# A vision tower block on one core: attention values computed turned, the bias split later, spare weights ahead of row loads

**Profiler page.** How to read it: one execution, slowest core, us unless ns; L and a number is a source line. 1 busy time by engine, 2 the same in 40 slices (tenths; PEclk the granted TensorE clock), 3 DMA queues, 4 the chain that set the end, 5 groups by cost and what they waited for, 6 DMA issues and landing times.

```text
span 207.0 us, 4202 instructions
## 1 busy us (share of the span) xinstructions
PE 170.0 (82%) x1620; PEld 117.1 (57%) x1620; DVE 106.9 (52%) x345; ACT 55.7 (27%) x137; POOL 68.7 (33%) x94
## 2 busy tenths in 40 slices
PE   2999949856887798569999999499999999976630
PEld 2677525445766687356778877486655555542210
DVE  0038494985557759691001688554527438445050
ACT  2013313355343332455540002602113123110000
POOL 3020576893199998870000000036001011010101
PEclk9999988998899999996999999769999999999696
DMA  6999912509993002999969100002699999999100
GB/s 191 319 417 414 291 38 62 141 15 200 278 418 135 0 0 57 402 434 424 437 275 336 73 2 0 0 29 85 217 413 407 424 416 419 418 416 398 50 6 14
DMA packets 11471, 46.95 MB, mean 227 GB/s; under 512 B 1405, under 2 KB 6527, under 8 KB 8120
## 3 DMA queue, kind: packets, MB, share of 16 engines
q1 hardware_dynamic: 10936, 45.45, 58.1%
q0 software_dynamic: 512, 1.19, 1.6%
HBM read 43.80 MB, written 3.03 MB: 226 GB/s over the span
## 4 chain that ended last, share of the span: by engine, by line
PE 50%; POOL 15%; DVE 14%; DMA 14%; issue 4%; SPq 1%; ACT 0%; POOLq 0%; DVEq 0%
PE bank L762 9%; PE bank L677 8%; PE bank L744 8%; DMA expert_w<-we_in 7%; PE bank L666 7%; DMA expert_w<-v_scratch 5%; PE bank L477 4%; POOL expert_w L1279 4%; PE bank L715 4%; POOL expert_w L1269 3%; PE bank L506 3%; DVE expert_w L837 2%; POOL biasb L1281 2%; DVE scr L867 2%; POOL mid L1286 2%
## 5 line engine op out<-in xcount | busy, mean ns | idle before, releaser
L762 PE MATMUL bank<-expert_w,scr 128*32 128x256 f32 x384 | 24.9, 397 | 3.8 <-DMA expert_w<-we_in 3.8
L1305 POOL DMA_INDIRECT out<-res,eti x6 | 5.9, 987 | 53.9 <-DVE res L1081 53.9
L744 PE MATMUL bank<-expert_w,scr 128*32 128x256 f32 x384 | 22.2, 380 | 1.7 <-DMA expert_w<-we_in 1.7
L1298 POOL DMA_INDIRECT chunk_rows<-pay,rowi x5 | 5.4, 1090 | 46.8 <-DVE rowi L1026 45.5
L762 PEld LDWEIGHTS bank<-expert_w,scr 128*32 128x32 f32 x384 | 12.6, 115 | 14.2 <-DMA expert_w<-we_in 5.2
L1201 ACT ACTIVATE scr<-bank 128x256 f32<-128x256 f32 x24 | 9.2, 383 | 40.4 <-PE bank L744 40.4
L477 PE MATMUL bank<-expert_w 128*128 128x256 f32 (+1 forms) x60 | 16.4, 431 | 3.9 <-DMA expert_w<-tokw_in 3.9
L666 PE MATMUL bank<-nT,expert_w 128*128 128x256 f32 (+1 forms) x64 | 17.9, 436 | 0.0
L677 PE MATMUL bank<-w,scr 128*128 128x256 f32 (+1 forms) x80 | 17.6, 380 | 0.0
L744 PEld LDWEIGHTS bank<-expert_w,scr 128*32 128x32 f32 x384 | 11.5, 110 | 10.3 <-DMA expert_w<-we_in 2.7
L677 PEld LDWEIGHTS bank<-w,scr 128*128 128x128 f32 (+1 forms) x80 | 14.3, 180 | 3.2 <-issue 0.3
(11 more groups left out here) (150 smaller groups left out, 282.3 us busy)
## 6 DMA issues: line engine op xcount, KB each, us to landing
expert_w<-we_in SPq DMA_DIRECT2D x8, 2048.0 KB, 16.2
expert_w<-we_in SPq DMA_DIRECT2D x16, 1024.0 KB, 12.6
expert_w<-xT_in SPq DMA_DIRECT2D x6, 288.0 KB, 4.2
expert_w<-v_scratch SPq DMA_DIRECT2D x3, 360.0 KB
chunk_rows<-pay SPq DMA_DIRECT2D x1, 1032.0 KB, 15.0
scr<-chunk_rows SPq DMA_DIRECT2D x2, 516.0 KB, 4.2
expert_w<-w_in SPq DMA_DIRECT2D x1, 1024.0 KB, 10.9
w<-w_in SPq DMA_DIRECT2D x1, 1024.0 KB, 12.3
```

What stands on the lines that cost most here:

```text
L744: last = pe.matmul(bank[s][g * SL:(g + 1) * SL, 0:FG], xeT[:, r % 2, k, s * SL:(s + 1) * SL], w1_of(e, g, k), start=False, stop=(k == KT - 1))
L762: last = pe.matmul(y[s * SL:(s + 1) * SL, 0:D], ehT[:, r % 2, s, j * SL:(j + 1) * SL], w2_of(place(r, s), j), start=False, stop=(j == FT - 1))
```

**Old kernel.**

| what | us |
|---|---|
| median of 3 runs (lowest to highest) | 209.64 (208.84 to 211.31) |
| profiled execution's own time | 209.01 |
| its span | 207.0 |
| TensorE busy | 170.0 (82%) |
| VectorE busy | 106.9 (52%) |
| ScalarE busy | 55.7 (27%) |
| GpSimd busy | 68.7 (33%) |
| row loads (`xr`) issued | 145.69 |
| first load of spare weights issued | 147.94 |
| last load of spare weights issued, landed | 179.21, 193.60 |

**Reference program.**

```
h = patches(x) @ tok_W                                  # (16, 36, 256)
q, k, v = split((layernorm(h) * g1 + b1) @ Wqkv + bqkv)  # rotary on q and k
attn = softmax(where(causal, -inf, q @ k.T / 4)) @ v
a = h + attn @ Wo + bo
a = a + gelu((layernorm(a) * g2 + b2) @ W1 + c1) @ W2 + c2
h = layernorm(h + a)
e = argmax(h @ Wr + br); gate = softmax(h @ Wr + br)[e]
out = layernorm(h + h + gate * (gelu(h @ eW1[e] + eb1[e]) @ eW2[e] + eb2[e]))
```

**Patch.**

1. The values product is turned. Heads go by two, not three (eight transposes of probabilities per pair, not six; `vb` has 32 columns per group and no column of ones). The values are the stationary operand, the turned probabilities the moving one, and the result comes out with channels on the partitions: per pair 16 products with 36 columns and 8 with 72, all with 32 stationary columns, of which the last 8 sum the probabilities over each head into the same layout. The turn of the outputs and its copy go; VectorE takes one reciprocal and one product over 128 x 144 per pair and writes the projection's operand.
2. GpSimd adds the residuals (`mid`, then `hx`) before it clears, loads and splits the biases; `bias` moves to `scr`. The wait for the split moves from SyncE to VectorE's one-hot rows.
3. SyncE waits for the second load of the values (two copies, not three) before it issues the first experts.
4. VectorE computes the owners' table before it copies the gathered rows; SyncE issues the first two spare weight loads ahead of the row loads, and the second row load after the first two loads of down weights.

```diff
@@ -41,14 +41,12 @@
-HG = 3
-GROUPS = [(o, min(HG, H - o)) for o in range(0, H, HG)]
-VW = HD + 1
+HG = 2
+HP = H // HG
+PW = 2 * SEQ
+VW = HG * HD
-HB = 3 * HG
-OT_AT = 2 * HB * VW
-HO = 2 * HB
...
-        vb = carve(IMGS * HO * VW).rearrange("p (i o c) -> p i o c", i=IMGS, o=HO)
+        vb = carve(IMGS * D).rearrange("p (i g c) -> p i g c", i=IMGS, g=HP)
-        bias = carve(BW)
...
-        nrm = [x2, scr[:, 0:NT * D].rearrange("p (i c) -> p i c", i=NT), pay]
+        scr = sb("scr", [P, 6336 + 576 + 16])
+
+        nrm = [x2, pay, pay]
+        bias = scr[:, 1024:1024 + BW]
...
-            sp.wait_ge(bias_clear, 1)
-            for q in range(3):
-                sp.dma_start(bias[q * SL:q * SL + E, :], eb_d).then_inc(bias_in, 16)
...
@@ -389,10 +381,13 @@
                         sp.dma_start(vrep[SEQ * j:SEQ * (j + 1), lo:hi, :],
                                      v_dram.rearrange("(i k) c -> k i c", k=SEQ)[:, lo:hi, :])\
                             .then_inc(vrep_in[part], 16)
+            sp.wait_ge(vrep_in[1], 16 * HG)
             for e in range(RES):
                 sp.dma_start(we[:, e * EXP_W:(e + 1) * EXP_W], we_d[e]).then_inc(we_in[e], 16)
+            sp.wait_ge(bias_clear, 1)
+            for q in range(3):
+                sp.dma_start(bias[q * SL:q * SL + E, :], eb_d).then_inc(bias_in, 16)
             sp.wait_ge(av_mm, PAIRS)
-            sp.wait_ge(bias_split, 3)
             for e in range(RES, E - 1):
                 sp.dma_start(we[:, e * EXP_W:(e + 1) * EXP_W], we_d[e]).then_inc(we_in[e], 16)
@@ -401,10 +396,7 @@
             n_rounds = rounds_in_use(sp)
-            sp.wait_ge(xs_out, 16 * NT)
             rows_of = xs_dram.rearrange("(r p) d -> p r d", p=P)
-            sp.dma_start(xr[:, 0:RF, :], rows_of[:, 0:RF, :]).then_inc(xr_in[0], 16)
-            sp.dma_start(xr[:, RF:NR, :], rows_of[:, RF:NR, :]).then_inc(xr_in[1], 16)
@@ -423,6 +415,8 @@
             o01 = [owner(k) for k in (0, 1)]
             for k in (0, 1):
                 spare_up(k, o01[k])
+            sp.wait_ge(xs_out, 16 * NT)
+            sp.dma_start(xr[:, 0:RF, :], rows_of[:, 0:RF, :]).then_inc(xr_in[0], 16)
             sp.wait_ge(up_slot[GP - 1], 2)
             o23 = [owner(k) for k in (2, 3)]
             for k in (2, 3):
@@ -430,6 +424,7 @@
             sp.wait_ge(round_mm, 1)
             for k in (0, 1):
                 spare_down(k, o01[k])
+            sp.dma_start(xr[:, RF:NR, :], rows_of[:, RF:NR, :]).then_inc(xr_in[1], 16)
             sp.wait_ge(up_slot[GP - 1], 3)
             o45 = [owner(k) for k in (4, 5)]
             for k in (4, 5):
@@ -578,36 +573,31 @@
                     pe.wait_ge(nT_ready[0], NT)
                     pe.wait_ge(qT_ready, NT)
                     pe.wait_ge(km_ready, NT)
-                for g, (o, nh) in enumerate(GROUPS):
-                    last = pe.transpose(bank45[0:nh * SEQ, g * P:(g + 1) * P],
-                                        prob[:, p % 2, o * SEQ:(o + nh) * SEQ], ident)
+                for g in range(HP):
+                    last = pe.transpose(bank45[0:HG * SEQ, g * P:(g + 1) * P],
+                                        prob[:, p % 2, g * HG * SEQ:(g + 1) * HG * SEQ], ident)
                 last.then_inc(pT_mm, 1)
 
             def values(p):
-
-
+                b = bank[6 + p % 2]
                 pe.wait_ge(pT_ready, p + 1)
-                pe.wait_ge(vb_ready, p + 2)
+                pe.wait_ge(vb_ready, p + 1)
                 if p == 0:
                     pe.wait_ge(vt_ready, NT)
-                if 1 <= p < PAIRS - 1:
-                    pe.wait_ge(on_ready, p)
-                    pe.wait_ge(oT_ready, p)
-                for g, (o, nh) in enumerate(GROUPS):
-                    dst = bank[(4 if p == PAIRS - 1 else 6) + g // 3][:, 0:2 * HB * VW].rearrange("p (i n) -> p i n", i=2)
-                    last = pe.matmul(dst[:, :, (g % 3) * HG * VW:(g % 3 + 1) * HG * VW], pT[0:nh * SEQ, p % 2, g, :],
-                                     vb[0:nh * SEQ, 2 * p:2 * p + 2, o:o + HG, :].rearrange("p i o c -> p i (o c)"),
-                                     start=True, stop=True)
+                if p >= 2:
+                    pe.wait_ge(oT_ready, p - 1)
+                same = cst("vmask")[0:HG * SEQ, 0:VW]
+                for t in range(KT):
+                    for im in range(2):
+                        for g in range(4):
+                            pe.matmul(b[g * VW:(g + 1) * VW, t * PW + im * SEQ:t * PW + (im + 1) * SEQ],
+                                      vb[0:HG * SEQ, 2 * p + im, 4 * t + g, :],
+                                      pT[0:HG * SEQ, p % 2, 4 * t + g, im * SEQ:(im + 1) * SEQ],
+                                      start=True, stop=True)
+                    for g in range(4):
+                        last = pe.matmul(b[g * VW:(g + 1) * VW, (KT + t) * PW:(KT + t + 1) * PW], same,
+                                         pT[0:HG * SEQ, p % 2, 4 * t + g, :], start=True, stop=True)
                 last.then_inc(av_mm, 1)
-
-            def turn_out(p):
-
-                pe.wait_ge(on_ready, p + 1)
-                if p == PAIRS - 1:
-                    pe.wait_ge(oT_ready, p)
-                for k in range(KT):
-                    last = pe.transpose(bank[6 + k][:, OT_AT:OT_AT + P], on[:, p % 2, k * P:(k + 1) * P], ident)
-                last.then_inc(oT_mm, 1)
 
             def out_proj(i):
 
@@ -633,18 +623,14 @@
             for p in range(2, PAIRS):
                 if p >= 3:
                     scores(p)
-                    turn_out(p - 3)
                 turn_probs(p - 1)
                 values(p - 2)
             out_proj(0)
             out_proj(1)
-            turn_out(PAIRS - 3)
             turn_probs(PAIRS - 1)
             values(PAIRS - 2)
+            out_proj(2)
             values(PAIRS - 1)
-            out_proj(2)
-            turn_out(PAIRS - 2)
-            turn_out(PAIRS - 1)
             transpose_tile(1, 0)
             out_proj(3)
             pe.wait_ge(oT_ready, PAIRS)
@@ -912,22 +898,10 @@
             def soft_out(p):
                 v.wait_ge(av_mm, p + 1)
-                if p >= 2:
-                    v.wait_ge(oT_mm, p - 1)
-                o4 = (bank45 if p == PAIRS - 1 else bank67)[:, :].rearrange("p (b n) -> p b n", b=2)[:, :, 0:2 * HB * VW]\
-                    .rearrange("p b (i o c) -> p b i o c", i=2, c=VW)
-                for im in range(2):
-                    r = slice(64 * im, 64 * im + 64)
-                    last = v.reciprocal(rinv[r, p % 2, :].rearrange("p (b h) -> p b h", b=2), o4[r, :, im, :, HD])
-                link(last)
-                for im in range(2):
-                    r = slice(64 * im, 64 * im + 64)
-                    last = v.tensor_tensor(
-                        on[r, p % 2, :].rearrange("p (b o c) -> p b o c", b=2, c=HD), o4[r, :, im, :, 0:HD],
-                        rinv[r, p % 2, :].rearrange("p (b h o) -> p b h o", b=2, o=1)
-                        .broadcast_to((64, 2, HB, HD)), ALU.mult)
-                last.then_inc(on_ready, 1)
-
+                b = bank[6 + p % 2]
+                link(v.reciprocal(rinv[:, p % 2, :], b[:, KT * PW:2 * KT * PW]))
+                v.tensor_tensor(oT[:, :, p * PW:(p + 1) * PW], b[:, 0:KT * PW].rearrange("p (t n) -> p t n", t=KT),
+                                rinv[:, p % 2, :].rearrange("p (t n) -> p t n", t=KT), ALU.mult).then_inc(oT_ready, 1)
@@ -947,6 +921,7 @@
                     add_x2(1)
                 if p >= 2:
                     soft_out(p - 2)
+            v.wait_ge(rows_cleared, 16)
             normalise(1, x2, 0, 2, by_pool=2)
@@ -1004,6 +979,7 @@
                                 cst("slotno")[:, r * P:(r + 1) * P].rearrange("p (o n) -> p o n", o=1)
                                 .broadcast_to((P, hi - lo, P)), ALU.is_equal).then_inc(perm_ready, 1)
 
+            v.wait_ge(bias_split, 3)
             place_rows(0, 0, 2)
@@ -1025,14 +1001,6 @@
 
-            def keep_gathered(r):
-                for k in range(KT):
-                    v.wait_ge(gather_mm, r * KT + k + 1)
-                    v.tensor_copy(xeT[:, r, k, :], bank[6 + k][:, 0:P]).then_inc(gather_ready, 1)
-
-            keep_gathered(0)
-            place_rows(1, 0, 2)
-            place_rows(1, 2, NT)
             link(v.tensor_tensor(cnt[:, 2, :], cnt[:, 3, :], cnt[:, 1, :], ALU.add))
@@ -1043,6 +1011,15 @@
             v.tensor_scalar(metai[:, 0:GP * RD], meta[:, :], float(E - 1), None, ALU.min).then_inc(meta_ready, 1)
             v.tensor_scalar(metai[:, GP * RD:GP * RD + 1], more[:, RD:RD + 1], float(RF), None, ALU.add)\
                 .then_inc(meta_ready, 1)
+
+            def keep_gathered(r):
+                for k in range(KT):
+                    v.wait_ge(gather_mm, r * KT + k + 1)
+                    v.tensor_copy(xeT[:, r, k, :], bank[6 + k][:, 0:P]).then_inc(gather_ready, 1)
+
+            keep_gathered(0)
+            place_rows(1, 0, 2)
+            place_rows(1, 2, NT)
```

(67 more changed lines are left out.)

**Forecast.** The prediction took TensorE's period per image pair, with its waits for VectorE, to bound attention, late GpSimd work to delay x2, and transfers to bind the tail. Sum: 209.6 - 8 (attention) - 1 (tail) = 200.6 us, range 197.5 to 204.5.

**After the run.** The kernel got slower, by 1.4% by the ratio, where I had predicted 200.6 us with a range of 197.5 to 204.5.

A forecast was written before the change was run, and what follows sets the result against it.

The forecast's parts named there:

- The gain in attention: Attention's image pairs on TensorE: a period of 3.1 instead of 4.23 us, over seven periods 8 us gained.
- 14 us of bias work moves behind, into slack: GpSimd, after attention: residual additions go first, so masks and additions finish before TensorE needs them; 14 us of work follows.
- The tail: Experts' rounds at the end: bound by transfers; spare weights leave near 144.8 instead of 147.94 us, which gives 1 us.
- since the row loads' bytes still have to pass: Tail's transfer queues: the reason given for counting only 1 us from issuing the spare weights earlier.
- the queues that I had called full: Tail: transfer queues said to be full from 150 to 190 us, so the loads' start counts.
- small products that don't overlap: Attention's value products: 0.136 us each, 3.3 us a pair, period 5.0 us, time about 214 us; slower given 0.04.

**Why the prediction was wrong.**

**The gain in attention was right.** I had said that a pair of images would cost TensorE 3.1 us in place of 4.23, and that seven periods would give 8 us. The six periods that can be read give 8.1 us, 18.97 in place of 27.09. Two terms inside were off in opposite directions. The 24 value products with 32 stationary columns take 27 ns each, not the 55 that I had allowed. But VectorE's reciprocal over 128 x 144 takes 1.05 us, where the two over 64 x 18 took 0.55, so that its two instructions on the outputs take 1.36 us in place of 1.48, and it now fills the period: at 2.8 us a pair it works without idle time, and TensorE waits 0.3 us and more for what hangs on it, where I had allowed 0.1. That the total came out so close is partly luck, since the six periods hold a slow one of 5.8 us before and a pause of 1.3 us after. The first two tiles of x2 were normalised at 74.0 us instead of 84.4.

**The step that failed is "14 us of bias work moves behind, into slack".** This is the main cause of the outcome. GpSimd had slack there, but VectorE had none: it was on the chain that ends attention, computing inverse roots for the last three tiles of x2 and normalising them. In the changed kernel instructions of 0.16 us took up to 2.45 us, each ending within 0.03 us of the end of a GpSimd instruction of the split, and three normalisations took 5.39 us instead of 1.05. The last statistics were ready 8.5 us earlier than before (80.82 against 89.27 us), but the normalisation that needs them started only 1.8 us earlier (91.28 against 93.06) and ended 2.6 us later (96.67 against 94.11), and the down products of the MLP started at 108.34 us, against 108.36. With nothing changed but a wait that holds the split until those tiles are normalised, the kernel took 205.1 us in place of 214.6 in the same session, 0.978 of before (0.967 to 0.989) in place of 1.021 (1.012 to 1.031): 9 us. The Trainium skill's page "SBUF — State Buffer", section "Who interferes with whom", says that a VectorE instruction with two SBUF inputs contends with a GpSimd instruction that reads SBUF for a pair of ports that the two engines share, that one in a mode that uses both ports contends too, and that the pair is locked exclusively, so that the other engine is blocked and not slowed. By that rule, the trace agrees: an instruction over 3 elements takes 2.45 us beside one of 2.6 us and ends with it, and a proportional slowdown would not give that.

The sign was in the profile before. GpSimd's additions of 0.72 us stood beside the same inverse roots there, and VectorE's three-element instructions took 0.57 and 0.65 us beside them, 0.16 after. I passed over them and did not ask what a longer partner would do. In its old place the split didn't slow VectorE: its two products from PSUM took 0.92 us at 54.2 us, with GpSimd idle, and 0.93 us at 71.2 us, in the middle of the split. What the same 14 us of GpSimd work cost VectorE depended on what stood beside them: nothing beside the attention's instructions, which read PSUM, and the whole gain of attention beside small ones that read and write SBUF alone.

**The tail was forecast as 1 us gained; it lost 3.8.** This is the second step that failed. I had argued that transfers bind it, so that the first spare weight load counts, "since the row loads' bytes still have to pass" in any order. The bytes pass; but round 2 needs the rows at once, while the spare weights are used two rounds later. Behind 2 MB of weights the 0.5 MB of rows took 8.1 us to land in place of 3.7. TensorE idled 3.4 us, and its granted clock went from 1.00 to 0.50 (2.4 to 1.2 GHz), at which the next 64 down products took 4.80 instead of 3.63 us. The following weight loads are issued when TensorE frees their buffers, so the queues that I had called full ran at 233 GB/s from 160 to 165 us, against 416 before. From round 1's up products to the end the tail took 63.8 us, where it had taken 60.0. With the row loads put first again it took 60.0 us, as before the change, so the owners' table computed earlier gave nothing either. In whole times, putting the row loads first took the median from 214.5 to 210.2 us (medians of two sessions), and with the split held from 205.3 to 201.0. The page "DMA: Bandwidth & Descriptors", section "Queues, rings and completion order", of the Trainium skill says that on each DMA engine the descriptors of one issuing queue are consumed in the order of the ring; by it the rows have to wait for the weights issued ahead, and the 8.1 against 3.7 us fit it.

**What is left when both are mended is the forecast's attention term.** With the split held and the row loads first the kernel takes 200.95 us, 0.961 of before (0.951 to 0.972), and 8.0 us under the 208.90 us of before in that session. Those are the 8 us of attention alone. That it lies so near the forecast of 200.6 us is in part luck: the forecast had 1 us more from the tail and started from 209.6 us. It isn't one for one either: the down products start 9.5 us earlier, the last weights land 7.9 us earlier, and the runs don't settle where the rest goes. The attention term was sound; the rival that I gave the other side, small products that don't overlap, was not what happened, and neither of the two real ones stood among my rivals.

What the runs don't settle: TensorE pauses 1.1 to 1.9 us near 60 us in all seven profiles of the changed attention, in the midst of a group of value products and with nothing that the profile shows as its cause, while the first two experts' weights load. In two of them the granted clock is at one half after it, until about 66 and 68 us. A 16 KB packet of the DMA queue that the profile calls "instruction" starts 0.4 to 1.4 us ahead of the pause in each of them; whether TensorE waits for it was not isolated. What it gave that SyncE waits for the second load of the values before it issues the first experts was not tested alone. Nor was it tried to put only the first row load ahead of the spare weights and leave the second where the change had it.

**What to carry to other kernels.**

Work moved off one engine's critical stretch has to be placed by what the other engines execute beside it, not by the idle time of its own: put long GpSimd instructions beside VectorE instructions that read PSUM, or where VectorE waits, and hold them there by a wait. When transfers bind the end and the compute engine's progress issues them, put first what it needs first, however small. A saturated queue in the old profile is no promise for the new one.

**What the runs showed of the hardware.**

- A VectorE instruction over 3 elements per partition took 2.45 us beside a GpSimd subtraction over 32 x 1280 (2.6 us), and 0.16 us without it; three normalisations over 128 x 256 took 5.39 us beside it, 1.05 us without. VectorE's products with an operand in PSUM kept their 0.92 to 0.93 us beside the same work.
- A reciprocal over 128 x 144 from PSUM takes 1.05 us, a product of the same shape, from PSUM too, 0.31 us.
- Float32 products with 32 stationary columns, which write in turn to four groups of 32 partitions, follow each other at 27 ns with 36 or 72 moving columns and at 55 ns with 256, at a granted clock of 1.00.
- An idle time of TensorE of 3.4 us in the tail and one of 9.2 us after attention were each followed by products at a granted clock of 0.50 (1.2 GHz). In the tail it was back at 1.00 by 159 us, and the 64 products took 4.80 instead of 3.63 us.
- 0.5 MB of rows issued on SyncE's queue behind 2 MB of weights landed after 8.1 to 8.3 us; issued ahead of them, after 3.6 to 3.8 us.
